# Attention accumulators with V-high and V-low products side by side

**Profiler page.** One profiled execution on the slowest core, in us unless ns is written; L12 is line 12 of the kernel. 1 busy time (PEld: TensorE's weight loads), 2 busy tenths in 40 slices (PEclk: granted clock), 3 DMA queues, 4 the chain that ended last, 5 costly groups with the idle time before them and its releaser, 6 DMA issues.

```text
span 383.9 us, 7229 instructions; the slowest of 8 cores (362.5 to 383.9 us)
## 1 busy us (share of the span) xinstructions
PE 350.1 (91%) x2949; PEld 188.8 (49%) x2949; DVE 271.2 (71%) x443; ACT 222.2 (58%) x335; POOL 171.6 (45%) x110
## 2 busy tenths in 40 slices
PE   0497999999999999999999999999679999999990
PEld 0133434444356666565656667654455444554550
DVE  2698477855277777777878879715777646889887
ACT  1263524265388888888999999804665421303372
POOL 2189539800066666666777775500531000203143
PEclk9988888888888888888999999999789999999997
DMA  7991990020002121210221110000000000000014
GB/s 182 297 312 61 231 251 2 2 55 1 0 2 60 26 55 32 50 37 23 64 56 30 29 28 3 3 2 2 0 0 2 0 0 3 0 2 2 0 55 164
DMA packets 8304, 20.35 MB, mean 53 GB/s; under 512 B 1616, under 2 KB 2000, under 8 KB 7632
## 3 DMA queue, kind: packets, MB, share of 16 engines
q1 hardware_dynamic: 8272, 19.90, 18.8%
HBM read 11.49 MB, written 2.10 MB: 35 GB/s over the span
## 4 chain that ended last, share of the span: by engine, by line
PE 77%; DVE 16%; DMA 3%; issue 2%; ACT 1%; POOL 1%; SPq 0%; POOLq 0%
PE PS L303 12%; PE PS L305 12%; PE PS L304 12%; PE PS L371 9%; PE PS L423 7%; PE PS L424 7%; PE PS L442 4%; PE PS L446 4%; PE PS L444 4%; DMA xn<-in_xT 3%; PE PS L550 2%; DVE xn L955 1%; DVE mx L1008 1%; DVE R L1145 1%; DVE R L1064 1%
## 5 line engine op out<-in xcount | busy, mean ns | idle before, releaser
L886 POOL TENSOR_TENSOR RP<-RP 128x768 f16<-128x768 f32 (+1 forms) x64 | 99.8, 1560 | 73.4 <-ACT RP L753 73.4
L1008 DVE TENSOR_REDUCE mx<-PS 128x1 f32<-128x1024 f32 x64 | 78.4, 1224 | 20.5 <-PE PS L371 20.2
L750 ACT ACTIVATE RP<-PS 128x1024 f16<-128x1024 f32 x64 | 65.6, 1025 | 16.3 <-PE PS L424 15.3
L442 PE MATMUL PS<-V,RP 128*128 128x65 f16 x512 | 56.8, 198 | 0.1
L444 PE MATMUL PS<-V,RP 128*128 128x64 f16 x512 | 56.6, 198 | 0.0
L446 PE MATMUL PS<-V,RP 128*128 128x65 f16 x512 | 56.5, 197 | 0.0
L442 PEld LDWEIGHTS PS<-V,RP 128*128 128x128 f16 x512 | 50.0, 100 | 9.8 <-issue 5.6
L444 PEld LDWEIGHTS PS<-V,RP 128*128 128x128 f16 x512 | 49.9, 100 | 8.5 <-issue 4.9
L423 PE MATMUL PS<-R 128*128 128x512 f16 x128 | 52.3, 408 | 0.4 <-DVE RP L1046 0.4
L424 PE MATMUL PS<-R 65*128 65x512 f16 x128 | 52.5, 410 | 0.0
L446 PEld LDWEIGHTS PS<-V,RP 128*128 128x128 f16 x512 | 49.8, 101 | 0.0
(11 more groups left out here) (193 smaller groups left out, 700.7 us busy)
## 6 DMA issues: line engine op xcount, KB each, us to landing
R<-R SPq DMA_DIRECT2D x48, 128.0 KB, 2.3
R<-in_w SPq DMA_DIRECT2D x1, 2048.0 KB, 15.9
out<-R SPq DMA_DIRECT2D x8, 256.0 KB, 2.0
xn<-in_xT SPq DMA_DIRECT2D x3, 512.0 KB, 7.5
RP<-in_w_pairs SPq DMA_DIRECT2D x3, 512.0 KB, 13.5
RP<-in_w_v SPq DMA_DIRECT2D x1, 1024.0 KB, 12.7
R<-in_w_ffn SPq DMA_DIRECT2D x1, 1024.0 KB, 17.3
R<-in_w_out SPq DMA_DIRECT2D x1, 1024.0 KB, 19.2
```

Of the source, the lines that this page charges most:

```text
L442: pe.matmul(dst, Ph[:, g % 3, a], V[:, kt, h * VW:h * VW + YW], start=(kt == 0 and q == 0), stop=False, skip_group_check=True)
L750: nc.scalar.activation(Ph[:, g % 3, :], scores, ACT.Exp, bias=LNPS, scale=0.125 / (WS * WS)).then_inc(ph_ok, 1)
L886: nc.gpsimd.tensor_tensor(Pl[:, g % 3, a], P32[:, g % 2, a], Ph[:, g % 3, a], ALU.subtract).then_inc(plo_p, 1)
L1008: vec.tensor_reduce(mx[:, h % 2, tt:tt + 1], PS[:, 6:8, :], AX.XY, ALU.max).then_inc(mx_red, 1)
```

**Starting point.**

| what | value |
| --- | --- |
| time, median of 3 runs | 400.33 us (386.39 to 400.39) |
| the profiled execution's own time | 385.95 us |
| its span on the slowest core (core 3) | 383.9 us |
| spans of cores 0 and 1, granted clock 0.985 and 0.990 | 362.5 and 363.7 us |
| spans of cores 2 to 7, granted clock 0.903 to 0.912 | 383.2 to 383.9 us |
| TensorE busy (core 3) | 350.1 us, 91% |
| VectorE busy | 271.2 us, 71% |
| ScalarE busy | 222.2 us, 58% |
| GpSimd busy | 171.6 us, 45% |

**Task.**

```python
x = group_norm_nchw(x, gn1_scale, gn1_offset)
qkv = jnp.einsum('nchw,oc->nohw', x, w_qkv) + b_qkv[None, :, None, None]
...
att = jax.nn.softmax(jnp.einsum('nhtd,nhsd->nhts', q * scale, k * scale), axis=3)
y = jnp.einsum('nhts,nhsd->nhtd', att, v)
y = jnp.swapaxes(y, 2, 3).reshape(n, c, h, w)
out = jnp.einsum('nchw,oc->nohw', y, w_out) + b_out[None, :, None, None]
out = group_norm_nchw(out, gn2_scale, gn2_offset)
return (x + out).transpose(0, 2, 3, 1)
```

**Modification.** The accumulator's four query blocks now stand 129 columns apart instead of 65, so that one accumulator covers 516 columns and its unused end reaches into the next bank (the fourth block uses only its first 65 columns). For query blocks 0 to 2, Ph is multiplied with all 129 columns of V of the head (64 high, the ones column, 64 low) in one matmul; the fourth block keeps its three matmuls. Pl x V-high goes on top of the first 65 columns as before. When the accumulator is read, VectorE divides the first 64 columns of all four blocks as before, and then adds the 64 V-low columns of blocks 0 to 2, scaled by the same reciprocal, with three further instructions. The division now ends in a `step`, a wait for its own completion.

```diff
+        acc2 = PS[:, 4:7, :].rearrange("p a b -> p (a b)")
+
         def acc(k):
-            return PS[:, 4 + k % 2, 0:4 * YW].rearrange("p (t e) -> p t e", e=YW)
+            a = 512 * (k % 2)
+            return acc2[:, a:a + 4 * VW].rearrange("p (t e) -> p t e", e=VW)
...
                 for q in range(4):
                     dst = acc(g // 4)[:, q, :]
-                    a = slice(c * TH + q * P, c * TH + (q + 1) * P)
-                    pe.matmul(dst, Ph[:, g % 3, a], V[:, kt, h * VW:h * VW + YW],
+                    a, w = slice(c * TH + q * P, c * TH + (q + 1) * P), VW if q < 3 else YW
+                    pe.matmul(dst[:, 0:w], Ph[:, g % 3, a], V[:, kt, h * VW:h * VW + w],
                               start=(kt == 0 and q == 0), stop=False, skip_group_check=True)
-                    pe.matmul(dst[:, 0:D], Ph[:, g % 3, a], V[:, kt, h * VW + YW:(h + 1) * VW],
-                              start=False, stop=False, skip_group_check=True)
-                    ins = pe.matmul(dst, Pl[:, g % 3, a], V[:, kt, h * VW:h * VW + YW],
+                    if q == 3:
+                        pe.matmul(dst[:, 0:D], Ph[:, g % 3, a], V[:, kt, h * VW + YW:(h + 1) * VW],
+                                  start=False, stop=False, skip_group_check=True)
+                    ins = pe.matmul(dst[:, 0:YW], Pl[:, g % 3, a], V[:, kt, h * VW:h * VW + YW],
                                     start=False, stop=(kt == TT - 1), skip_group_check=True)
...
                 step(vec.reciprocal(rc[:], acc(k)[:, :, D]))
-                vec.tensor_tensor(y_tok[:, 4 * hf:4 * hf + 4, h * D:(h + 1) * D], acc(k)[:, :, 0:D],
-                                  rc[:].unsqueeze(2).to_broadcast([P, 4, D]), ALU.mult).then_inc(y_ok, 1)
+                step(vec.tensor_tensor(y_tok[:, 4 * hf:4 * hf + 4, h * D:(h + 1) * D], acc(k)[:, :, 0:D],
+                                       rc[:].unsqueeze(2).to_broadcast([P, 4, D]), ALU.mult))
+                for q in range(3):
+                    y = y_tok[:, 4 * hf + q, h * D:(h + 1) * D]
+                    ins = vec.scalar_tensor_tensor(out=y, in0=acc(k)[:, q, YW:], scalar=rc[:, q:q + 1], in1=y,
+                                                   op0=ALU.mult, op1=ALU.add)
+                ins.then_inc(y_ok, 1)
```

**After the run.** The edit cost 0.93% of the run time.

The changed kernel took 404.18 us (median of 5 runs, 389.74 to 404.74) beside 400.33 us before. The ratio of the two is 1.0093, 95% interval 1.0064 to 1.0122: slower by 0.9%, about 3.6 us of 386. The times of both kernels fall into two groups 14 us apart (386 and 400 before, 390 and 404 after), by the granted clock of a die; the ratio compares runs of the lower group.

A forecast was written before the change was run, and what follows sets the result against it. TensorE was taken to bound the 64 attention units: 4.4 us lost waiting for maxima less 2 us saved gives 2.4 us longer than the 400.33 us median; forecast 402.5 us, range 388 to 406, chance of within 2% 0.83.

The forecast's parts named there:

- TensorE bounds the attention units at either clock: 64 attention units: TensorE busy almost without a gap at full clock and at 0.81, so savings count at once.
- a late maximum costs it at once: Score matmuls need the maximum's banks: it ends at 200.38, they go at 200.56 at full clock, so no slack.
- the added instructions cost 0.7 us per reading: At each of 16 accumulator readings: three VectorE 128x64 instructions at some 0.2 us, plus a 0.12 us wait.
- 0.6 us is lost per reading at full clock and 0.2 at 0.81, 12 times: TensorE time lost at the 12 readings that maxima still follow: 0.6 us at full clock, 0.2 us at 0.81.
- The estimated 4.4 us of loss: Core throttled until 180 us: 7 readings x 0.2 plus 5 x 0.6 us of TensorE time lost.
- the term for the saving: 6 of 24 narrow matmuls removed per attention unit: 5 ns x 6 x 64 = 2 us saved on TensorE.
- the net was forecast at 2.4 us: Whole kernel, core throttled until 180 us: 4.4 us lost less 2 us saved, so 2.4 us longer.
- The rival that small VectorE instructions overlap and TensorE never waits: Accumulator readings: added VectorE instructions fit into its idle time; with its other half, about 397 us; no separate chance given.
- its other half: Same rival, narrow matmuls: held back by their weight loads, so a merged one saves more than estimated.

**Why the prediction was right, and where a step was off.**

The main cause: in the changed kernel VectorE's reading of an accumulator takes 0.70 us longer, it stands in VectorE's list ahead of the next row maximum, and TensorE, which has no other slack in these units, waits for that maximum. With VectorE's additional instructions alone on the old matmuls the kernel was 1.06% slower than before (0.84 to 1.28%), about 4.1 us; with the merged matmuls alone it was 0.22% faster (0.12 to 0.33%), about 0.85 us; the change itself is 0.93% slower (0.64 to 1.22%). The loss of the one less the gain of the other, 3.2 us, agrees with the 3.6 us measured within the intervals.

- That TensorE bounds the attention units at either clock, and that a late maximum costs it at once, was right at full clock: its matmul came 0.69 us late behind a reading, and its busy time fell from 29.74 to 28.66 us in 30. At a granted clock of 0.81 TensorE was as full (29.98 us of 30 before, 29.82 after), but all but 0.16 of the 0.70 us was absorbed. VectorE's idle time ahead of the low-part subtraction fell from 5.2 to 2.4 us between 100 and 180 us.
- That the added instructions cost 0.7 us per reading (three at 0.2, a wait of 0.12) was right: from the reciprocal to the next subtraction the trace has 1.26 us in place of 0.55. The Trainium skill (VectorE: DVE Perf Modes, Rules for kernel authors) advises keeping the number of instructions small for chained VectorE operations, and not the number of semaphores. The trace agrees on the first: a 64-element instruction of this form took 279 ns, a 512-element one 751 ns, so an eighth of the elements cost over a third of the time. On the second the measurement decides: with the wait added, the instruction behind the division began 0.46 us after it in place of 0.34, so the wait cost 0.12 us.
- That 0.6 us is lost per reading at full clock and 0.2 at 0.81, 12 times, was right: with the additions alone it was 0.62 and 0.16. The estimated 4.4 us of loss measured 4.1. The 0.6 us was worked out from where the maximum and its matmuls stood. The 0.2 us rested only on VectorE being less busy at 0.81 (21.46 us of 30 beside 25.40), which gives its direction and not its size, so that it came so near is partly luck.
- The step that was off is the term for the saving. It took 5 ns for each of 6 matmuls in all 64 units, 2 us, and the merge alone gave 0.85. The 5 ns were estimated from rows at full clock, where 4 ns per matmul came out (a head of 8 units went from 16.89 to 16.70 us), and were then applied to the 32 units at a granted clock of 0.81 too. There a head went from 19.44 to 19.42 us: two matmuls cost what their columns cost, and merging gives next to nothing. With the 5 ns counted in the 32 units at full clock alone, the saving would have been estimated at 1 us and the net loss at about 3.4 us. The Trainium skill (TensorE: Matmul & The Clock Gate, "Wait — 56ns, not 53.3ns?") states a fixed cost of about 2.5 ns per matmul that shows only at the 2.4 GHz level. The trace agrees in kind, with 4 ns for these narrow matmuls at a granted clock of 1.00. The 512-column matmuls start 0.216 to 0.22 us apart there and 0.26 at 0.81, where 512 columns at 0.81 of 2.4 GHz are 0.263 us, so that these rows leave nothing beside the columns.
- So the net was forecast at 2.4 us and measured at 3.6: the side was right, and the change is smaller than 2%, as forecast. The time forecast, 402.5 us (400.33 and 2.4 are 402.7), is beside 404.18 measured; the range of 388 to 406 us is so wide that this time lying in it tests little, and the difference is the better test. The rival that small VectorE instructions overlap and TensorE never waits is refuted: TensorE waited 3.2 us for the maximum on one core, against 0.3. So is its other half, that the narrow matmuls were held back by their weight loads and a merged one saves more: it saved 4 ns for each matmul removed, less than the 5 forecast.
- The place of the additions is the reason and not their sum. With the same three instructions put one each behind the next three maxima, where VectorE idled 0.38 us at full clock, the kernel took 386.25 us beside 386.4 before in the same series, 0.9991 of it (0.998 to 1.0001), although VectorE was busy 281.2 us, more than the 279.3 of the change. And with three further instructions at the same place the kernel took 397.53 us, 2.87% over before: another 0.55 us per reading at 0.81 and 0.57 at full clock, for 0.58 us added. The slack had been used up, and TensorE then waited for the low-part subtraction too (3.2 us, 0.4 in the changed kernel) beside the maximum (5.7 us, 3.2).

**What to carry to other kernels.**

When work moves from the bounding engine to one that is 71% busy, ask which instruction of the second engine the first one waits for, and how much idle time lies right ahead of that instruction; work cut into pieces that fit the idle time behind it in several units was nearly free here, and work in one piece ahead of it is paid for as far as it exceeds that idle time: 0.62 of 0.70 us at full clock. A saving that is a fixed part per instruction has to be read at each clock at which the stage runs, since here it was 4 ns per matmul at full clock and under 1 ns at 0.81. When a stage runs at two clocks, make the sum for each: the same 0.7 us cost 0.16 us in one and 0.62 in the other.

**What the runs showed of the hardware that was not expected.**

- At a granted clock of 0.81 two matmuls of 65 and 64 columns cost TensorE what one of 129 does: a head of eight units went from 19.44 to 19.42 us with 48 matmuls fewer, where at full clock 0.19 us was saved.
- The clock of 0.81 ended at nearly the same time in every kernel, whatever the progress of the work, and with TensorE busy without a gap there before and after the change. In windows of 2 us it first showed over 0.81 between 184 and 188 us: on core 3, 0.92 in 184 to 186 before, and in 186 to 188 it was 1.00 after, 0.92 with the additions alone and 0.88 with them spread; in 186 to 188 it was 0.90 with the merge alone (core 2) and 0.94 with twice the additions (core 7), a kernel that was then over 4 us behind. Why it ends there was not tried.
